# Two mixture layers computed for the selected token and expert pairs, shared expert first

**Trace summary.** How to read it: one execution, slowest core, us unless ns; L and a number is a source line. 1 busy time by engine, 2 the same in 40 slices (tenths; PEclk the granted TensorE clock), 3 DMA queues, 4 the chain that set the end, 5 groups by cost and what they waited for, 6 DMA issues and landing times. The chain is left out here.

```text
span 3533.9 us, 60153 instructions
## 1 busy us (share of the span) xinstructions
PE 2963.0 (84%) x20382; PEld 2309.9 (65%) x20382; DVE 1729.1 (49%) x3286; ACT 1342.5 (38%) x2493; POOL 802.0 (23%) x867
## 2 busy tenths in 40 slices
PE   5887989996777346999976699988999999899988
PEld 4665877774554124666653488877888787678777
DVE  5663444443455664666644456652333333444444
ACT  3443444442444444555524422212222232444443
POOL 1102433342554002222215000000000000334333
PEclk8876999997777568999987799999999999899999
DMA  4000000000000100000001100000000000300000
GB/s 167 0 0 22 1 1 1 0 0 32 1 0 0 72 0 26 7 4 4 4 3 61 67 14 6 6 5 25 1 0 0 0 0 0 120 7 1 6 6 6
DMA packets 20307, 59.79 MB, mean 17 GB/s; under 512 B 3680, under 2 KB 13408, under 8 KB 18016
## 3 DMA queue, kind: packets, MB, share of 16 engines
q1 hardware_dynamic: 20192, 58.37, 4.4%
HBM read 56.27 MB, written 2.10 MB: 17 GB/s over the span
## 5 line engine op out<-in xcount | busy, mean ns | idle before, releaser
L1585 PE MATMUL banks<-halves_L_ffn 128*128 128x512 f32 (+1 forms) x4800 | 914.5, 348 | 65.7 <-PEq L1611 26.2
L1585 PEld LDWEIGHTS banks<-halves_L_ffn 128*128 128x128 f32 x4800 | 749.8, 195 | 186.9 <-issue 96.1
L1487 POOL TENSOR_TENSOR halves_L_ffn<-arena,halves_L_ffn 128x512 fp32r<-128x512 f32 (+1 forms) x388 | 386.6, 1017 | 616.3 <-POOLq L1485 611.5
L1082 PE MATMUL banks<-h_features,arena 128*128 (+1 forms) x3072 | 353.5, 277 | 3.1 <-PEq L119 3.1
L1082 PEld LDWEIGHTS banks<-h_features,arena 128*128 128x128 f32 x3072 | 347.5, 193 | 5.9 <-issue 3.8
L1072 PE MATMUL banks<-arena 128*128 128x512 f32 x640 | 287.6, 599 | 7.0 <-PEq L119 7.0
L1674 DVE TENSOR_TENSOR halves_L_ffn<-arena,halves_L_ffn 128x512 fp32r<-128x512 f32 x200 | 145.9, 730 | 211.7 <-DVEq L1673 211.7
L1146 PE MATMUL banks<-arena,work_L_xattn 128*128 128x256 f32 x1024 | 241.6, 391 | 3.8 <-PEq L1144 3.8
L1553 ACT ACTIVATE halves_L_ffn<-arena 128x512 fp32r<-128x512 f32 x200 | 126.4, 632 | 309.7 <-ACTq L1552 309.7
L952 ACT ACTIVATE work_L_self<-banks 128x512 f32<-128x512 f32 x192 | 114.6, 597 | 274.4 <-ACTq L155 274.4
L1146 PEld LDWEIGHTS banks<-arena,work_L_xattn 128*128 128x128 f32 x1024 | 195.3, 196 | 35.3 <-issue 9.6
(11 more groups left out here) (269 smaller groups left out, 4501.0 us busy)
## 6 DMA issues: line engine op xcount, KB each, us to landing
arena<-in_L_ffn_at_experts SPq DMA_DIRECT2D x1, 9600.0 KB, 25.2
arena<-in_L_ffn_at_experts SPq DMA_DIRECT2D x25, 384.0 KB, 10.5
arena<-in_L_ffn_at_w SPq DMA_DIRECT2D x4, 1024.0 KB, 6.0
arena<-in_L_xattn_at_wq SPq DMA_DIRECT2D x2, 2048.0 KB, 8.1
arena<-in_L_xattn_at_wo SPq DMA_DIRECT2D x2, 2048.0 KB, 15.4
arena<-in_values SPq DMA_DIRECT2D x32, 128.0 KB, 2.2
x_tokens<-in_x SPq DMA_DIRECT2D x4, 512.0 KB, 5.6
arena<-in_L_self_at_wq SPq DMA_DIRECT2D x1, 2048.0 KB, 8.2
```

Source lines behind the costliest of these rows:

```text
L1082: ins = pe.matmul(out[:, t * P:t * P + P], weights(4 * c + t, k), G["hT"][:, k, bass.ds(i * P, P)], start=(k == 0), stop=(k == KT - 1))
L1487: pool.tensor_tensor(b.low[:, part], w["experts"][:, ORDER[m], part], b.high[:, part].bitcast(F32), ALU.subtract)\
L1585: ins = pe.matmul(out, a, b, start=start and n == 0, stop=stop and n == 2, **more)
```

**Starting point.**

| what | before |
|---|---|
| median of the runs | 3527.41 us |
| the profiled execution's own time | 3535.73 us |
| span of its trace | 3533.9 us |
| TensorE (PE) busy | 2963.0 us, 84% |
| VectorE (DVE) busy | 1729.1 us, 49% |
| ScalarE (ACT) busy | 1342.5 us, 38% |
| GpSimd (POOL) busy | 802.0 us, 23% |
| matmuls of the two mixtures (L1585), TensorE busy | 914.5 us |
| memory traffic | 59.79 MB, mean 17 GB/s |

**Reference program.**

```python
def _swiglu(t, wa, wb, wo):
    h = jax.nn.silu(t @ wa.T) * (t @ wb.T)
    return h @ wo.T
scores = jax.nn.softmax(t @ gate_w.T, axis=-1)
weights, indices = jax.lax.top_k(scores, TOP_K)
for e in range(N_EXPERTS):
    w_e = jnp.sum(jnp.where(indices == e, weights, 0.0), axis=-1)
    y = y + _swiglu(t, w1[e], w3[e], w2[e]) * w_e[:, None]
z = _swiglu(t, sw1, sw3, sw2)
return (y + z).reshape(shape)
```

**Modification.** Each mixture now computes the routed experts for the selected pairs alone. The pairs are sorted by expert into slots of 128 rows, 48 slots in the first mixture and 80 in the last, each slot of one expert. The normalised rows are first stored to memory; GpSimd gathers the 128 rows of a slot with an indirect DMA and scatters its 128 results with another. TensorE turns the gathered rows, reads the slot's expert number into a register and multiplies with that expert's weights in plain fp32; the high and low parts are gone. The shared expert of all 16 token tiles, as two halves of 176 (32 units), stands ahead of the slots, and the routing is worked out between those units. Behind the slots the scattered rows are read back tile by tile, weighted and added to x. In the attention in front of the last mixture two VectorE operations for each tile are added. Cut to its core (the old functions are printed above):

```diff
+            if L["tail"] == "hid":
+                x = G["x"][:, i, :]
+                link(e.scalar_tensor_tensor(out=x, in0=src, scalar=G["gate"][:, L["gate"]:L["gate"] + 1], in1=x,
+                                            op0=ALU.mult, op1=ALU.add))
+                link(e.scalar_tensor_tensor(out=src, in0=src, scalar=r, in1=w["next_row"], op0=ALU.mult, op1=ALU.mult))
...
-        def products(out, lhs, rhs, start, stop, **more):
-
-            for n, (a, b) in enumerate(((lhs.high, rhs.high), (lhs.high, rhs.low), (lhs.low, rhs.high))):
-                ins = pe.matmul(out, a, b, start=start and n == 0, stop=stop and n == 2, **more)
...
+        sp.dma_start(rows_out.rearrange("(t p) d -> p t d", p=P), G["h1"]).then_inc(sem("rows_stored"), 16)
...
+        for b in range(4):
+            sp.wait_ge(sem(f"{L['name']}_scattered{b}"), 16 * (NT // 4))
+        ys = y_out[0:K * TOKENS, :].rearrange("(t p k) d -> t p (k d)", p=P, k=K)
...
+        for t in range(TILES):
+            if t >= 4:
+                sp.wait_ge(sem("parts_used"), 1).then_inc(sem("parts_used"), -1)
+            sp.dma_start(s["yk"][:, t % 4, :], ys[t]).then_inc(sem(f"parts_in{t % 4}"), 16)
...
+        def gather(j):
+            if j >= 4:
+                pool.wait_ge(sem("gathered_used"), 1).then_inc(sem("gathered_used"), -1)
+            pool.indirect_dma_start(s["xs"][:, j % 4, :], None, rows_out, bass.IndirectOffsetOnAxis(s["from"][:, j:j + 1], 0))\
+                .then_inc(sem(f"{L['name']}_gathered{j % 4}"), 16)
+        def scatter(j):
+            pool.wait_ge(sem("y_ready"), 1).then_inc(sem("y_ready"), -1)
+            pool.indirect_dma_start(y_out, bass.IndirectOffsetOnAxis(s["to"][:, j:j + 1], 0), s["ys"][:, j % 4, :], None)\
+                .then_inc(sem(f"{L['name']}_scattered{j % 4}"), 16)
+        pool.wait_ge(sem("rows_stored"), 16).then_inc(sem("rows_stored"), -16)
+        pool.wait_ge(sem("slots_ready"), 1).then_inc(sem("slots_ready"), -1)
+        for j in range(4):
+            gather(j)
+        for j in range(NT):
+            if j + 4 < NT:
+                gather(j + 4)
+            scatter(j)
...
+        def y(j):
+            act.wait_ge(sem("y_full"), 1).then_inc(sem("y_full"), -1)
+            if j >= 4:
+                act.wait_ge(sem(f"{L['name']}_scattered{j % 4}"), 16 * (j // 4))
+            own(act.activation(s["ys"][:, j % 4, :], y_bank[j % 2][:, 0:DIM], ACT.Copy))
+            act.sem_inc(sem(f"y_free{j % 2}"), 1)
+            act.sem_inc(sem("y_ready"), 1)
...
+        def gates(b, tokens, weights):
+            for k in range(KT):
+                ins = pe.matmul(g_bank[b][:, 0:2 * INTER], tokens(k), weights(k), start=(k == 0), stop=(k == KT - 1))
+            ins.then_inc(sem("gate_full"), 1)
+        def turn(b):
+            pe.wait_ge(sem("act_ready"), 1).then_inc(sem("act_ready"), -1)
+            for q in range(2):
+                ins = pe.transpose(t_bank[b][0:HALF, q * P:q * P + P], s["act"][:, b, q * HALF:(q + 1) * HALF], ident)
+            ins.then_inc(sem("turned_full"), 1)
+        def down(b, out, weights, start, stop):
+            pe.wait_ge(sem("turned_ready"), 1).then_inc(sem("turned_ready"), -1)
+            for q in range(2):
+                ins = pe.matmul(out, s["aT"][0:HALF, b, q, :], weights(q), start=start and q == 0, stop=stop and q == 1)
             return ins
...
+        def shared_rest(t0, u, units):
+            t, a = t0 + u // 2, u % 2
+            turn(a)
+            if u + 1 < units:
+                shared_gates(t0, u + 1)
+            if a == 0:
+                pe.wait_ge(sem(f"y_free{t % 2}"), 1).then_inc(sem(f"y_free{t % 2}"), -1)
+            ins = down(a, y_bank[t % 2][:, 0:DIM], lambda q: w["down"][0:HALF, E + a, q, :], a == 0, a == 1)
+            if a == 1:
+                ins.then_inc(sem("shared_full"), 1)
...
+        logits()
+        arrived("chunk_in0")
+        shared_gates(0, 0)
+        ranks()
+        for u in range(2 * FRONT):
+            shared_rest(0, u, 2 * FRONT)
+            if 0 <= u - 2 < 4 * K:
+                place(u - 2)
+        for c in range(1, 5):
+            arrived(f"chunk_in{c}")
+        pe.wait_ge(sem("experts_ready"), 1).then_inc(sem("experts_ready"), -1)
+        expert = {}
+        def stage(j):
+            expert[j] = pe.value_load(s["expert"][0:1, j:j + 1], min_val=0, max_val=E - 1)
+            pe.wait_ge(sem(f"{L['name']}_gathered{j % 4}"), 16 * (j // 4 + 1))
+            for k in range(KT):
+                ins = pe.transpose(xt_bank[j % 2][:, k * P:k * P + P], s["xs"][:, j % 4, k * P:k * P + P], ident)
+            ins.then_inc(sem("tokens_full"), 1)
+        def slot_gates(j):
+            pe.wait_ge(sem("tokens_ready"), 1).then_inc(sem("tokens_ready"), -1)
+            if j + 4 < NT:
+                pe.sem_inc(sem("gathered_used"), 1)
+            gates(j % 2, lambda k: s["xT"][:, j % 2, k, :], lambda k: w["gu"][:, bass.ds(expert[j], 1), k, :])
+        stage(0)
+        stage(1)
+        slot_gates(0)
+        for j in range(NT):
+            if j + 2 < NT:
+                stage(j + 2)
+            turn(j % 2)
+            if j + 1 < NT:
+                slot_gates(j + 1)
+            pe.wait_ge(sem(f"y_free{j % 2}"), 1).then_inc(sem(f"y_free{j % 2}"), -1)
+            down(j % 2, y_bank[j % 2][:, 0:DIM], lambda q: w["down"][0:HALF, bass.ds(expert[j], 1), q, :], True, True)\
+                .then_inc(sem("y_full"), 1)
...
+        def product(b):
             e.wait_ge(sem("silu_ready"), 1).then_inc(sem("silu_ready"), -1)
+            e.tensor_tensor(s["act"][:, b, :], s["silu"][:, b, :], g_bank[b][:, INTER:2 * INTER], ALU.mult)\
+             .then_inc(sem("act_ready"), 1)
+        def shared_y(t):
+            e.wait_ge(sem("shared_full"), 1).then_inc(sem("shared_full"), -1)
+            x = G["x"][:, t, :]
+            link(e.scalar_tensor_tensor(out=x, in0=y_bank[t % 2][:, 0:DIM], scalar=gate, in1=x, op0=ALU.mult, op1=ALU.add))
+            e.sem_inc(sem(f"y_free{t % 2}"), 1)
...
+        def hot(n):
+            for m in range(4):
+                i = 4 * n + m
+                k, t = i // TILES, i % TILES
+                if i >= 8:
+                    e.wait_ge(sem("hot_used"), 1).then_inc(sem("hot_used"), -1)
+                e.tensor_scalar(s["hot_row"][:, i % 8, :], iota, s["row"][:, k, t:t + 1], None, ALU.is_equal)
+                link(e.tensor_scalar(s["hot_col"][:, i % 8, :], iota[:, 0:NT], s["col"][:, k, t:t + 1], s["id"][:, k, t:t + 1],
+                                     ALU.is_equal, ALU.mult))
+                e.sem_inc(sem("hot_ready"), 1)
...
+        def tokens(j):
+            e.wait_ge(sem("tokens_full"), 1).then_inc(sem("tokens_full"), -1)
+            e.tensor_copy(s["xT"][:, j % 2], xt_bank[j % 2][:, 0:DIM].rearrange("p (k n) -> p k n", k=KT))\
+             .then_inc(sem("tokens_ready"), 1)
+        def combine(t):
+            e.wait_ge(sem(f"parts_in{t % 4}"), 16).then_inc(sem(f"parts_in{t % 4}"), -16)
+            x = G["x"][:, t, :]
+            for k in range(K):
+                link(e.scalar_tensor_tensor(out=x, in0=s["yk"][:, t % 4, k * DIM:(k + 1) * DIM], scalar=s["mix"][:, k, t:t + 1],
+                                            in1=x, op0=ALU.mult, op1=ALU.add))
+            if t + 4 < TILES:
+                e.sem_inc(sem("parts_used"), 1)
+            if not final:
+                link(e.bn_stats(G["stats"][:, t, :], x))
+            elif t % 4 == 3:
+                e.sem_inc(sem("out_ready"), 1)
+        pick()
+        product(0)
+        weigh()
+        places()
+        product(1)
+        destinations()
+        shared_y(0)
+        for u in range(2, 2 * FRONT):
+            product(u % 2)
+            if u - 2 < 4 * K:
+                hot(u - 2)
+            if u - 2 == 4 * K - 1:
+                slots()
+                experts()
+                mixing()
+            if u % 2 == 1:
+                shared_y(u // 2)
+        tokens(0)
+        tokens(1)
+        for j in range(NT):
+            product(j % 2)
+            if j + 2 < NT:
+                tokens(j + 2)
+        for t in range(TILES):
+            combine(t)
...
-    dict(name="L0_ffn", kind="mixture", topk=2, renorm=False, gate=4, eps=1e-5, tail="hT"),
+    dict(name="L0_ffn", kind="mixture", topk=2, slots=48, renorm=False, gate=4, eps=1e-5, tail="hT"),
...
-    dict(name="L3_ffn", kind="mixture", topk=4, renorm=True, gate=7, eps=None, tail="final"),
+    dict(name="L3_ffn", kind="mixture", topk=4, slots=80, renorm=True, gate=7, eps=None, tail="final"),
```

More of the change, by code:

```diff
@@ L45 @@
 U8 = mybir.dt.uint8
+U32 = mybir.dt.uint32
+I32 = mybir.dt.int32
 X = mybir.AxisListType.X
@@ L1403, in mixture_buffers @@
 def mixture_buffers(L, ar):
[L1405 to L1408, removed]
+    w = {"consts": ar.get(2 * P + TILES + EXPERTS), "router": ar.get(KT, EXPERTS), "gu": ar.get(EXPERTS + 2, KT, 2 * INTER),
+         "down": ar.get(EXPERTS + 2, 2, DIM)}
@@ L1409, in mixture_buffers, with mixture_work @@
```

(205 more changed lines are left out.)

189 lines of the change are left out of this document (79 added, 110 removed).

**Predicted.** TensorE was taken to bound the changed part. The first mixture was to take 310 us against 509, the last 449 against 518: 268 us less, with perhaps 10 given back in attention, making 3270 us, range 3140 to 3430.

**Effect.** Faster: a run takes 5.4% less time than it did.

The changed kernel takes 3340.43 us, the median of four runs (3331.38 to 3341.55), against 3530.15 us for the kernel before on the same occasions. The ratio is 0.9455, with a 95% interval of 0.9434 to 0.9477: faster by some 190 us. The forecast was 3270 us, with a range of 3140 to 3430 us; the direction was right and the range held the time, but a quarter of the expected gain is missing.

A forecast was written before the change was run, and what follows sets the result against it.

The forecast's parts named there:

- The slots: Routed slots in both mixtures: 3.7 us each, 178 us for 48 and 296 us for 80.
- The shared units: Ahead of the slots: 2.7 us a unit, 86 us for 32 in each mixture, with routing ahead hidden behind them.
- the forecast's 194: Start plus shared units ahead of the slots: 10 + 86 us in the first mixture, 12 + 86 in the last.
- 22 us of start: Starting each mixture ahead of its shared units: 10 us in the first, 12 us in the last.
- Behind the slots: Weighted adds with statistics and reload after the slots: about 36 us for 32 adds, 55 us for 64.
- The attention in front: Two operations added to the attention before the last mixture: may give back 10 us.
- The way to a slower kernel: GpSimd's gather-scatter round at 6 us a slot: 294 us more, ending at 3564; break-even 5.7; chance of slower 0.14.

**Why the prediction was right in direction and too low by 70 us.**

**The main cause.** The kernel became 190 us faster because TensorE no longer multiplies every token with every expert. The dense matmuls of the two mixtures stretched over 509 and 511 us, with TensorE busy for 476 and 475 us of them; in their place stand 128 slots at 3.2 us, 414 us in all, beside the shared expert and the adds. That the slots are the price, and TensorE's work the price of a slot, was shown from both sides: with 16 more slots, which hold nothing, the kernel took 46.2 us more, 2.9 us for each, and with all but four gathers of a mixture left out a slot still took 2.9 to 3.0 us, with TensorE busy for 96 to 98% of it. At 2.9 to 3.2 us a slot some 60 more slots would have used the gain up, an estimate from these numbers.

The change also drops the high and low parts, and no run puts these back alone. By the traces that did not make a product cheaper: 2,400 matmuls of 512 columns took 601.1 us, so the three that make one product are 0.75 us or 1.5 ns a column, and the plain fp32 gates of the slots take 2.1 ns a column (189.7 us for 256 of 352 columns). What fell is the number of rows: 2,048 tokens with 16 experts are 32,768 in each mixture, and the slots hold 6,144 and 10,240.

**The slots: mechanism right, allowance too large.** The forecast took 3.7 us a slot, 3.1 of matmuls and 0.6 for the register read and the gathers. The trace has 3.2 us, and 414 us in place of 474. The expert number read into a register adds no wait that can be seen: with all but four gathers left out, the slots of the last mixture ran at 2.93 us with TensorE busy 98% of the time. The wait for gathers is real but small: without them the slots of the two mixtures were 27 to 34 us shorter together.

**The shared units: this is the step that failed.** The forecast said that 32 units take 86 us in each mixture, after 10 or 12 us of start, and that the routing hides behind them: 96 and 98 us. From the first router matmul to the first turn of gathered rows it was 163.0 and 174.6 us, 144 us more in all. A unit does take 2.65 us, as priced, but only where VectorE is free for its product and no routing matmul stands in between. VectorE works in its program order, and there it waited for a tile's down products before making the next unit's product (3.91 us for every other unit), and made most of the routing ahead of the units (two units in the first 32 us). Moving the add alone behind the next product gave 36.7 us back; spreading the routing between the units' products as well gave 61.7 us in all, at 3278.69 us. The routing did not hide behind the units, the units waited for the routing.

In that last kernel the way to the first gathered row was still 133.2 and 153.4 us, 93 us above the forecast's 194. Part of it could not hide at all, as it is TensorE's own: the router, ranks and placement matmuls sum to 67 us there, where the forecast had 22 us of start and no other term for them. TensorE was idle for 52 us of the two fronts, 20 of these in two waits in which VectorE made the slots' tables and the pairs' weights ahead of the next unit's product. The 45 us above the allowance and the 52 us of waiting, with the units a few us below their price, make up the 93; this is an estimate, as rows of different groups can overlap. No run took this rest away.

**Behind the slots: right.** Forecast 36 and 55 us, measured 36.7 and 53.7; the forecast does not say what it took for the statistics and the reload, so only the sums can be compared. The timeline of the trace after shows the first weighted adds of the last mixture (start, length, operation and count, idle time before):

```profile
3291.67 2.38 DVE L1807 SCALAR_TENSOR_TENSOR x_tokens<-work_L_ffn,x_tokens 128x256 f32<-128x256 f32 x4 [9.88 <-DVEq L1804]
3294.40 1.75 DVE L1807 SCALAR_TENSOR_TENSOR x_tokens<-work_L_ffn,x_tokens 128x256 f32<-128x256 f32 x3 [0.35 <-DVEq L1804]
```

Four adds that depend on each other take 2.38 us, 0.6 each with the gaps inside, where the forecast had 0.42 and a gap of 0.24; ahead of the first lie 9.88 us, in which the last slot ends, is scattered and the first rows are read back.

**The attention in front: nothing.** The forecast gave 10 us back for two more VectorE operations on a tile. From the first to the last transpose at the ends of the two last attentions it was 913.1 us before and 913.4 after: the two operations cost nothing that can be seen.

**The way to a slower kernel was not taken.** The forecast's danger was GpSimd, which issues a gather and a scatter for every slot in order: at 6 us a round the kernel would have been slower. A gather takes 0.97 us of GpSimd and lands 2.8 us after its issue, a scatter 0.99 and 2.4 us, and with four buffers the next gather is asked for well ahead; GpSimd was busy for 1.9 us of a slot's 3.2.

The sum: 144 us more in front, 60 us less in the slots, about 1 less behind them and 10 less in the attention make 73 us, and the kernel came 70 us above the forecast. Stretches with the same code differ by some 10 us between these executions, so the agreement to 3 us means little. That the forecast was not off by the whole 144 us is luck: the allowance for the slots was too large where the front was too small.

**What to carry to other kernels.**

A stage that is to hide behind matmuls has to be woven into the order of the engine that feeds those matmuls: price the feeding engine's program order, wait by wait, and not only its busy time, which here was 54 us of 150. Put an operation that waits for the current unit's last product behind the operation that the next unit waits for. What the routing itself runs on TensorE does not hide behind TensorE's matmuls: give it a term of its own. Work that is selected and gathered pays here as long as the padded slots times one slot's time, with the routing, the shared expert and the adds behind, stay below the dense work; gathers asked for ahead cost about a tenth of a slot at most here.

**What the runs showed of the hardware.**

- An indirect DMA of 128 rows of 1 KB, 128 KB, kept GpSimd 0.97 us as a gather and 0.99 us as a scatter, and landed 2.8 and 2.4 us after its issue (medians of 128 each). All traffic in the stretches of the slots came to 78 and 79 GB/s.
- The page "DMA: Bandwidth & Descriptors" of the Trainium skill, section "Anatomy of one DMA — SWDGE (gpsimd) path", gives 2.0 us and bytes over 436 GB/s for one DMA from GpSimd; that makes an estimate of 2.3 us for 128 KB. The measured 2.4 and 2.8 us lie 0.1 and 0.5 us above it.
- The granted clock was 0.50, the lower of its two levels (1.2 GHz), in the stretch from 2842 to 2865 us, in which TensorE first waited 9.8 us for the transfer of the router's constants and then ran the router's matmuls. These 32 matmuls of 16 columns took 13.5 us. Their weight loads show a median of 0.333 us, against 0.19 us for those of the gates of the slots, where the clock was 0.97 to 0.99. The lines are that stretch of the trace after, in the columns used above, and the router's matmuls of the last mixture; the columns behind their count are the shortest, median and longest duration in ns, and the first and last start in us.

```profile
2842.00:2865.00 23.00, 13.79 (x65) 13.79 (x65) 0.00 (x0) 0.19 (x1) 0.46 (x2) 0.50 0.96 287
...
L1575 PEld LDWEIGHTS banks<-arena,h_features x64: 288/333/337, 2851.2 to 2864.6; 128*128 128x128 f32 x64
L1575 PE MATMUL banks<-arena,h_features x64: 374/374/396, 2851.2 to 2864.7; 128*128 128x16 f32 x64
```

A load starts every 0.21 us (13.5 us for 64), though each is 0.333 us long, so they overlap; a product of only 16 columns is far from free here.
